# Division, residual, projection and next table of each block inside the attention runs, and three banks of sums in place of four

**Profiler page.** How to read it: one execution, slowest core, us unless ns; L and a number is a source line. 1 busy time by engine, 2 the same in 40 slices (tenths; PEclk the granted TensorE clock), 3 DMA queues, 4 the chain that set the end, 5 groups by cost and what they waited for, 6 DMA issues and landing times. The chain is left out here.

```text
span 7453.6 us, 106044 instructions
## 1 busy us (share of the span) xinstructions
PE 5117.6 (69%) x16862; PEld 2947.9 (40%) x16862; DVE 4254.7 (57%) x11359; ACT 2953.5 (40%) x11888; POOL 4775.7 (64%) x5023
## 2 busy tenths in 40 slices
PE   2987777777777746667675666665666664667776
PEld 1444444443333323444443444433443433333333
DVE  3125555554444466767765677764677766444444
ACT  0320000000000047777775777774777774100000
POOL 0017777767777727777736777762777772577777
PEclk9997777777777777777776777787778777776666
DMA  3444444433333334444424444443444441333333
GB/s 107 149 143 118 118 118 118 117 101 105 106 106 106 106 117 132 137 134 134 135 82 120 134 134 134 137 113 122 134 134 134 137 134 48 98 112 112 112 111 106
DMA packets 481149, 885.83 MB, mean 119 GB/s; under 512 B 162507, under 2 KB 299637, under 8 KB 480694
## 3 DMA queue, kind: packets, MB, share of 16 engines
q0 software_dynamic: 240176, 662.04, 32.4%
q1 hardware_dynamic: 197264, 176.89, 7.2%
q10 hardware_dynamic: 43254, 41.93, 1.8%
HBM read 775.32 MB, written 102.58 MB: 118 GB/s over the span
## 5 line engine op out<-in xcount | busy, mean ns | idle before, releaser
L461 POOL DMA_INDIRECT rows_a<-table,stage_a x4992 | 4765.7, 955 | 2128.9 <-issue 1089.3
L586 PE MATMUL ps<-rows_a,hot_a 128*128 128x256 f32 (+1 forms) x4992 | 2130.8, 540 | 833.4 <-DMA rows_a<-table,stage_a 570.3
L1615 ACT ACTIVATE rows_a<-rows_a,ex_a 128x64 f32<-128x64 f32 x9984 | 2399.7, 334 | 0.0
L1671 PE MATMUL ps<-rows_a,hot_a 128*128 128x260 f32 x4992 | 1947.1, 512 | 263.0 <-DVE agg L1535 254.7
L549 DVE TENSOR_TENSOR agg<-agg,ps 128x256 f32 (+1 forms) x2496 | 1047.5, 420 | 1481.7 <-PE ps L586 1463.8
L586 PEld LDWEIGHTS ps<-rows_a,hot_a 128*128 128x128 f32 x4992 | 1077.5, 253 | 1800.1 <-DVE agg L549 905.3
L1671 PEld LDWEIGHTS ps<-rows_a,hot_a 128*128 128x128 f32 x4992 | 1019.9, 239 | 574.2 <-issue 439.3
L1535 DVE TENSOR_TENSOR agg<-agg,ps 128x260 f32 x2496 | 1037.6, 416 | 300.4 <-PE ps L1671 113.0
L1660 PE MATMUL ps<-am_a,hot_a 1*128 1x4 f32 x312 | 86.5, 345 | 553.7 <-DVE am_a L1518 553.7
L1804 ACT ACTIVATE root_a<-mv_a,eps 128x1 f32<-128x1 f32 x49 | 14.4, 295 | 1040.7 <-DVE mv_a L1827 1040.7
L1450 DVE TENSOR_TENSOR el_a<-rows_a,mneg 128x64 f32<-128x64 f32 x156 | 41.8, 268 | 651.3 <-DMA rows_a<-table,stage_a 651.3
(11 more groups left out here) (276 smaller groups left out, 3891.0 us busy)
## 6 DMA issues: line engine op xcount, KB each, us to landing
rows_a<-table,stage_a POOLq DMA_INDIRECT x4992, 2.8
dstt_a<-dloc_dram SPq DMA_DIRECT2D x156, 512.0 KB
table<-ob SPq DMA_DIRECT2D x50, 1024.0 KB, 4.4
table<-obg SPq DMA_DIRECT2D x149, 130.0 KB, 2.0
x_dram<-cur ACTq DMA_DIRECT2D x1, 6400.0 KB, 28.4
cur<-x_dram ACTq DMA_DIRECT2D x1, 6400.0 KB, 31.2
table<-ob SPq DMA_DIRECT2D x50, 128.0 KB, 1.7
table<-ob_a ACTq DMA_DIRECT2D x49, 128.0 KB
```

The costliest lines, as they stand in the source:

```text
L461: nc.gpsimd.indirect_dma_start(out=rows[:, j, 0:width], out_offset=None, in_=table, in_offset=bass.IndirectOffsetOnAxis(ap=stage[:, j:j + ...
L586: nc.tensor.matmul(ps[n % banks][:, 0:width], hot[:, m % nbuf, j, :], rows[:, n % RING, :], start=True, stop=True).then_inc(step_done, 1)
L1615: ins = nc.scalar.mul(a, a, ex[:, k % GV, s, h:h + 1])
L1671: nc.tensor.matmul(ps[j % banks][:, 0:W4], hot[:, j, :], rows[:, k % GV * UG + j, :], start=True, stop=True).then_inc(step_done, 1)
```

**Starting point.**

| what | before |
|---|---|
| time, median of three runs (lowest to highest) | 7459.04 us (7442.75 to 7459.76) |
| the profiled execution: its time, its span | 7455.44 us, 7453.6 us |
| busy in the span: PE, PE weight load | 5117.6 us (69%), 2947.9 us (40%) |
| VectorE, ScalarE, GpSimd | 4254.7 us (57%), 2953.5 us (40%), 4775.7 us (64%) |
| row gathers on GpSimd (L461) | 4992, 955 ns each |
| mean granted TensorE clock | 0.768 |

**Computes.**

```python
def _gat_layer(h, W, al, ar, src, dst, residual):
    feat = (h @ W).reshape(N, H, D)
    el = jnp.sum(feat * al[None], axis=-1)
    er = jnp.sum(feat * ar[None], axis=-1)
    e = jax.nn.leaky_relu(el[src] + er[dst], NEG_SLOPE)
    m = jax.ops.segment_max(e, dst, num_segments=N)
    m = jnp.where(jnp.isfinite(m), m, jnp.zeros_like(m))
    ex = jnp.exp(e - m[dst])
    den = jax.ops.segment_sum(ex, dst, num_segments=N)
    a = ex / jnp.maximum(den[dst], 1e-09)
    out = jax.ops.segment_sum(a[:, :, None] * feat[src], dst, num_segments=N)
    if residual:
        out = out + h.reshape(N, H, D)
    return jax.nn.relu(out).reshape(N, H * D)
...
h = _gat_layer(x, W0, al0, ar0, src, dst, residual=True)
h = _gat_layer(h, W1, al1, ar1, src, dst, residual=True)
h = _gat_layer(h, W2, al2, ar2, src, dst, residual=False)
...
x = _layernorm(x + _L2_gnn_ref(...), axis=-1)
# then, in the last layer
h = x @ W
norm = deg_inv_sqrt[src] * deg_inv_sqrt[dst]
out = jax.ops.segment_sum(h[src] * norm[:, None], dst, num_segments=N)
x = _layernorm(x + out, axis=-1)
```

**Modification.** The stage between two runs is gone. The class `BesideGat` (runs `a2`, `a3`) and the class `BesideLast` (run `a4`) put its work for one block into the batch of the run in which that block's last tile has been summed (`BATCH_OF`), at fixed places between the tiles: on VectorE maximum, reciprocal, division and sum (and in `BesideLast` the layer norm's statistics and scaling, four blocks later, with the roots taken by fours on ScalarE); on TensorE two transposes and two matmuls into the bank `ps[3]`; on ScalarE the copies; on SyncE the store of the next table. What is left of the last blocks follows the last batch. The next layer's weights are loaded and multiplied with `al` and `ar` inside the run too. The sums of the tiles use banks 0 to 2 in turn, not 0 to 3; `dst_t` has two buffers, not three; the splitting of `er` in three parts stands at the head of the run; the SyncE loop is unrolled. The packed block numbers (`packed`, `four_blocks`) are gone.

```diff
+    slot_bank = ps[3]
+    BATCH_OF = {-(-done_by(i) // UG): i for i in range(NB)}
+    LAG = 4
+    OUTS = 4
+    def next_attention(n):
+        class BesideGat:
...
+            def dve(self, dve, k, at):
...
+                i = BATCH_OF.get(k)
+                if i is None:
+                    return
+                by_head = agg[:, i, :].rearrange("p (h w) -> p h w", h=H)
+                if at == 3:
+                    dve.wait_ge(self.added, self.banks + done_by(i))
+                    if i:
+                        dve.wait_ge(self.weighed, i)
+                    nc.vector.tensor_scalar(self.rd[:], by_head[:, :, DH:DH + 1].rearrange("p h o -> p (h o)"), 1e-9, None,
+                                            ALU.max).then_inc(self.most, 1)
+                elif at == 4:
+                    dve.wait_ge(self.most, i + 1)
+                    nc.vector.reciprocal(self.rd[:], self.rd[:]).then_inc(self.inverse, 1)
+                elif at == 5:
+                    dve.wait_ge(self.inverse, i + 1)
+                    if i:
+                        dve.wait_ge(self.joined, i)
+                    nc.vector.tensor_tensor(heads(self.part[:]), by_head[:, :, 0:DH],
+                                            self.rd[:].unsqueeze(2).to_broadcast([P, H, DH]), ALU.mult).then_inc(self.weighed, 1)
+                elif at == 7:
+                    dve.wait_ge(self.weighed, i + 1)
+                    if n == 0:
+                        if i == 0:
+                            dve.wait_ge(self.moved, 16)
+                        nc.vector.tensor_tensor(cur[:, i, :], self.part[:], cur[:, i, :], ALU.add).then_inc(self.joined, 1)
+                    else:
+                        nc.vector.scalar_tensor_tensor(out=cur[:, i, :], in0=cur[:, i, :], scalar=0.0, in1=self.part[:],
+                                                       op0=ALU.max, op1=ALU.add).then_inc(self.joined, 1)
+            def turn(self, pe, i):
+                pe.wait_ge(self.joined, i + 1)
+                if i:
+                    pe.wait_ge(self.taken, i)
+                nc.tensor.transpose(slot_bank[:, 0:P], cur[:, i, 0:P], ident[:])
+                nc.tensor.transpose(slot_bank[:, P:2 * P], cur[:, i, P:D], ident[:]).then_inc(self.turned, 1)
+            def times(self, pe, i):
+                pe.wait_ge(self.xt_ready, i + 1)
+                if i == 0:
+                    pe.wait_ge(self.weights, 4)
+                for h in range(2):
+                    mm = nc.tensor.matmul(slot_bank[:, 0:D + 2 * H], self.xt[:, h, :], self.w[:, h, :], start=h == 0,
+                                          stop=h == 1)
+                mm.then_inc(self.mm_done, 1)
+            def pe(self, pe, k, at):
+                i = BATCH_OF.get(k)
+                if i is None:
+                    return
+                if at == 9:
+                    self.turn(pe, i)
+                elif at == 13:
+                    self.times(pe, i)
+            def copy_xt(self, act, i):
+                act.wait_ge(self.turned, i + 1)
+                if i:
+                    act.wait_ge(self.mm_done, i)
+                nc.scalar.activation(self.xt[:].rearrange("p h e -> p (h e)"), slot_bank[:, 0:2 * P],
+                                     ACT.Relu).then_inc(self.xt_ready, 1)
+            def copy_out(self, act, i):
+                u = i % OUTS
+                act.wait_ge(self.mm_done, i + 1)
+                if i >= OUTS:
+                    act.wait_ge(self.stored[u], 16 * (i // OUTS))
+                nc.scalar.copy(heads(self.ob[:, u, :])[:, :, 0:DH], heads(slot_bank[:, 0:D]))
+                nc.scalar.copy(heads(self.ob[:, u, :])[:, :, DH:DH + 1].rearrange("p h o -> p (h o)"), slot_bank[:, D:D + H])
+                nc.scalar.copy(er_all[:, i, :], slot_bank[:, D + H:D + 2 * H]).then_inc(self.taken, 1)
+            def act(self, act, k, at):
+                if at == 7 and BATCH_OF.get(k - 1) is not None:
+                    self.copy_out(act, BATCH_OF[k - 1])
+                elif at == UG and BATCH_OF.get(k) is not None:
+                    self.copy_xt(act, BATCH_OF[k])
+            def sp(self, sp, k):
+                i = BATCH_OF.get(k)
+                if i is None:
+                    return
+                to = tables[2 + n][bass.ds(place_of(sp, i, 0, (NB - 1) * P), P), :]
+                sp.lower_ap_dma(to)
+                sp.wait_ge(self.taken, i + 1)
+                sp.dma_start(to, self.ob[:, i % OUTS]).then_inc(self.stored[i % OUTS], 16)
+            def dve_last(self, dve):
+                for at in (3, 4, 5, 7):
+                    self.dve(dve, KG, at)
+            def pe_last(self, pe):
+                self.turn(pe, NB - 1)
+                self.times(pe, NB - 1)
+            def act_last(self, act):
+                if BATCH_OF.get(KG - 1) is not None:
+                    self.copy_out(act, BATCH_OF[KG - 1])
+                self.copy_xt(act, NB - 1)
+                self.copy_out(act, NB - 1)
+            def sp_last(self, sp):
+                for u in range(OUTS):
+                    sp.wait_ge(self.stored[u], 16 * -(-(NB - u) // OUTS))
+        return BesideGat
...
+    class BesideLast:
...
+        def dve(self, dve, k, at):
+            before = BATCH_OF.get(k - 1)
+            if at == 0 and before is not None and before % LAG == LAG - 1:
+                self.invert(dve, before // LAG)
+            i = BATCH_OF.get(k)
+            if i is None:
+                return
+            by_head = agg[:, i, :].rearrange("p (h w) -> p h w", h=H)
+            if at == 1 and i >= LAG:
+                self.normalise(dve, i - LAG)
...
+            elif at == 8:
+                dve.wait_ge(self.joined, i + 1)
+                if i:
+                    dve.wait_ge(self.spread, i)
+                nc.vector.bn_stats(self.st6[:], cur[:, i, :]).then_inc(self.stats, 1)
+            elif at == 11:
+                dve.wait_ge(self.stats, i + 1)
+                nc.vector.bn_aggr(self.mv[:, i, :], self.st6[:]).then_inc(self.spread, 1)
...
+        def invert(self, dve, g):
+            dve.wait_ge(self.rooted, g + 1)
+            nc.vector.reciprocal(self.rstd[:, self.group(g)], self.root[:, self.group(g)]).then_inc(self.scale, 1)
+        def normalise(self, dve, j):
+            dve.wait_ge(self.scale, j // LAG + 1)
+            nc.vector.tensor_scalar(cur[:, j, :], cur[:, j, :], self.mv[:, j, 0:1], self.rstd[:, j:j + 1], ALU.subtract,
+                                    ALU.mult).then_inc(self.normed, 1)
+        def roots(self, act, g):
+            of = self.group(g)
+            act.wait_ge(self.spread, of.stop)
+            nc.scalar.activation(self.root[:, of], self.mv[:, of, 1:2].rearrange("p b o -> p (b o)"), ACT.Sqrt,
+                                 bias=eps[:]).then_inc(self.rooted, 1)
...
+        def act(self, act, k, at):
+            i, before = BATCH_OF.get(k), BATCH_OF.get(k - 1)
+            if at == 3 and before is not None and before % LAG == LAG - 1:
+                self.roots(act, before // LAG)
...
+        rest = tuple(range(NB - 1 - LAG, NB))
+        def dve_last(self, dve):
+            full, last = (NB - 1) // LAG - 1, (NB - 1) // LAG
+            self.invert(dve, full)
+            for q, at in zip(self.rest, ((3, 4), (5,), (7, 8), (11,))):
+                self.normalise(dve, q)
+                for a in at:
+                    self.dve(dve, KG, a)
+            self.invert(dve, last)
+            self.normalise(dve, NB - 1)
+        def pe_last(self, pe):
+            pe.wait_ge(self.added, self.banks + S)
+            for q, j in enumerate(self.rest):
+                if q >= 2:
+                    self.times(pe, j - 2, ps[2 + q % 2])
+                self.turn(pe, j, ps[q % 2])
+            for q in (len(self.rest), len(self.rest) + 1):
+                self.times(pe, self.rest[0] + q - 2, ps[2 + q % 2])
+        def act_last(self, act):
+            first = self.rest[0]
+            self.roots(act, (NB - 1) // LAG - 1)
+            self.copy_out(act, first - 1, slot_bank)
+            self.copy_xt(act, first, ps[0])
+            self.copy_xt(act, first + 1, ps[1])
+            self.roots(act, (NB - 1) // LAG)
+            for q in range(len(self.rest)):
+                self.copy_out(act, first + q, ps[2 + q % 2])
+                if q + 2 < len(self.rest):
+                    self.copy_xt(act, first + q + 2, ps[q % 2])
...
+    def aggregate_gat(name, table, beside, of_kind):
...
-        banks = 4
+        banks = 3
...
+        er_parts = sem(f"er_parts_{name}")
+        after = of_kind(c, added, banks, moved)
...
+                nc.vector.memset(whole[:], -BIG).then_inc(borders, 1)
+                part = lambda q: er3[:, :, :, q:q + 1].rearrange("p b h o -> p b (h o)")
+                nc.vector.tensor_copy(part(0), er_all[:]).then_inc(er_parts, 1)
                 nc.vector.tensor_copy(count, iota_f[:]).then_inc(counted, 1)
```

(207 more changed lines are left out.)

78 lines of the change are left out of this document (41 added, 37 removed).

**After the run.** Faster: a run takes 3.6% less time than it did.

| | before | after |
|---|---|---|
| time, median of four runs (lowest to highest) | 7459.4 us (7442.75 to 7461.3) | 7190.0 us (7188.38 to 7192.55) |
| ratio, 95% interval | | 0.9644 (0.9627 to 0.9661) |
| span of the profiled execution | 7453.6 us | 7188.1 us |
| mean granted TensorE clock | 0.768 | 0.792 |

A forecast was written before the change was run, and what follows sets the result against it. GpSimd's row gathers were taken to set the pace. From 7459.4 us before, 309 us off the gaps between runs, less 12 us allowed for batches and function changes, gave 7162 us, range 7135 to 7205.

The forecast's parts named there:

- What stays of each gap: Between runs, of 478.4 us without gathers about 54, 54 and 61 us stay, so 309 us come off.
- the drain: After a run's last gather: about 37 us for the last batches stays in each gap, with 3 us for slower drain.
- The third gap: Ahead of the last aggregation: about 61 us stays, with five blocks and a normalisation behind the run.
- Does the added work fit into the batch?: In each batch: VectorE 1.2, TensorE 2 and ScalarE 1.1 us more should go into 3.7 us to spare.
- The strongest way to a slower kernel: In 156 batches, VectorE and TensorE waits take the spare time and 2.0 us or more: 7470 us; slower 0.02.
- the allowance of 12 us for the batches: In attention runs: 12 us for batches where added work doesn't fit and for Exp/Sqrt changes in the last.
- The function changes on ScalarE for the roots: In the last attention run: changes between Exp and Sqrt on ScalarE, covered by the 12 us allowed.

**Why the prediction was right, and which of its terms was too small.**

**The main cause.** GpSimd's gathers, one every 1.25 us, set the pace of every aggregation run, and between runs none could start until the whole next table stood in DRAM. The change moves the making of that table into the run. The time without a gather ahead of the second and third attention and the last aggregation fell from 139.88 + 146.90 + 191.63 = 478.4 us to 52.48 + 57.14 + 55.56 = 165.2 us. With the last of the three stages alone put back its 191.9 us of idle time returned, and the kernel was 114.1 us slower than one with the whole change (and each new table stored twice) on the same chip. There that gap was 57.7 us, so 134.2 us come from the gap, and 19.5 us go the other way for the gathers that lose time beside the new work (1071.2 against 1051.7 us). So the gain lies in these gaps.

**What stays of each gap** was put at 37 us of drain, about 8 us for the last block, the block ends, 4.4 us of start and 3 us of slower drain: 54, 54 and 61 us, 169 in all. Measured: 52.5, 57.1 and 55.6 us, 165.2 in all. That step held. Of its terms the drain, from the last gather to the last sum, was put at 40 us and took 40.7, 41.3 and 42.1 us. The third gap was put too high: the five last blocks overlap on four engines, and the last of them is in its buffer 7.6 us after the last sum (6117.3 to 6124.9 us). In the first gap the last block goes from the end of its last sum to the end of its last copy in 3.9 us, ahead of its store:

```profile
3862.99 0.43 DVE L1769 TENSOR_TENSOR agg<-agg,ps 128x260 f32 x1 [0.44 <-PE ps L1909]
...
3864.20 0.42 DVE L1279 TENSOR_TENSOR cur<-part_n,cur 128x256 f32<-128x256 f32 x1
...
3865.60 1.19 PE L1296 MATMUL ps<-wg,xt_n 128*128 128x264 f32 x4 [0.47 <-ACT xt_n L1313]
...
3867.14 0.18 ACT L1323 COPY er_all<-ps 128x4 f32<-128x4 f32 x1
```

**Does the added work fit into the batch?** It was said that 1.2 us on VectorE, 2 us on TensorE and 1.1 us on ScalarE a batch go into the 3.7 us that VectorE waits for the gathers. They did: VectorE still waited 3.4 us a batch, and the pauses between gathers stayed at 0.30 us. The strongest way to a slower kernel, TensorE and VectorE held up by three banks and fixed places, at 2.0 us in each of 156 batches, did not come (by its own terms, 312 us on top of 7150 or 7162, it was 7462 to 7474 us and not 7470): three banks in the kernel before gave 1.0002 of its time (0.9992 to 1.0011), though TensorE's waits for a bank rose from 51.2 to 146.3 us in 600 us.

**The term that was mis-sized** is the allowance of 12 us for the batches: the three runs grew by 15.6, 12.8 and 22.5 us, 50.9 us in all. It was argued as waiting, that is as batches that miss their slack. The runs showed another mechanism, which the prediction did not have: the gather instructions themselves got longer, without any wait. The measured 7190 us are 28 us above the forecast of 7162, and in its range (7135 to 7205) by the range's width: of the 39 us that were missing, 4 came back from the gaps and 4 from an earlier start that the prediction did not count. With the divided sums in PSUM, so that the join (`cur` = `cur` + `part`, 128x256) reads one operand from SBUF and not two, the three runs were 11.3, 10.6 and 14.2 us shorter than in the kernel with the whole change and doubled stores on the same chip, and the ratio to before went from 0.9644 to 0.9592. So 36 of the 50.9 us are this one instruction of 0.41 us on VectorE, once a block; the trace of the kernel after has 32.9 us of it in the gathers beside a join, and a gather that the join meets early takes up to 1.49 us instead of 0.95. The gathers pace the kernel, so each of these lengthenings reaches the end. The Trainium skill says it in "SBUF — State Buffer", section "Who interferes with whom": a VectorE instruction with two inputs in SBUF contends with a GpSimd instruction that reads SBUF, since its second input comes through the read interface that the two engines share, and one with at most one input there, outside the 2-port modes, does not. This case's trace agrees for the join, where the two overlap early in a gather: up to 0.54 us longer with two, nothing with one. It does not agree for the division that makes `part` from two inputs in SBUF: 27 times it started 0.17 to 0.29 us behind a gather, and no gather was longer. There the measurement decides: two inputs in SBUF are not enough by themselves, and what sets the two instructions apart stays open.

Of the other 15 us, 5 are one longer gather near the head of each run (4.5, 10.2 and 5.0 us before, 7.3, 10.0 and 7.3 us after). Their cause was not tried; with nothing beside the third attention its long gather still took 6.8 us, so it is not the work of the blocks. The rest is about 10 us. Some 3 us of it need no cause in the change: the three runs that the change leaves alone are also 0.8, 1.1 and 1.2 us longer in the profile of after. What remains was not taken apart by a run; in the third attention the layer norm's scaling adds a further VectorE instruction a block, and the gathers near it are often 0.05 to 0.09 us longer.

**Doubling the stores** of the tables left the time where it was (0.9650 against 0.9644) and the attention runs too (1066.0 and 1068.1 us for the first two, 1067.0 and 1068.1 with single stores on the same chip). So sharing the DMA engines with the new stores costs nothing that can be measured here. The function changes on ScalarE for the roots (a table load of 1.28 us each) stayed in its spare time: VectorE waits 3.6 us a batch for the gathers in the third attention too (187.5 us in 52 batches).

In sum: 313 us off the gaps where 309 were forecast, 51 us given back where 12 were allowed, 4 us from an earlier start and 1 us lost in the last run: a gain of 265.5 us in the spans, where 297 were forecast.

**What to carry to other kernels.**

When one engine's instructions pace a kernel, look first for the stretches in which it issues none, and move the work that holds it back beside it; the room for that is the time the other engines wait for it in a batch, not their idle share. Then price the moved work a second time by what it shares with the pacing engine: with GpSimd issuing indirect DMAs, a VectorE instruction of 0.41 us with both operands in SBUF cost it 0.21 to 0.28 us a time in the mean, and holding one operand in an idle part of a PSUM bank took 36 us off the three runs for a change of a few lines. Look in the trace which instruction it is: another one of the same length with two inputs in SBUF cost 0.01 us a time where it stood.

**What the runs showed of the hardware.**

The loss depends on where in the gather's 0.95 us the VectorE instruction starts. In the second attention a join (the sum of a block's divided sums and the residual, 0.41 us) that started 0.2 us ahead of a gather made it 0.09 us longer, one 0.05 us behind it 0.33, one 0.23 us behind it 0.52; from 0.31 us on there was no loss. (Three joins stood 0.53 us behind a gather that was 0.10 us longer, but it was that also with the join reading PSUM, so this is not the join's.) For the starts 0.2 us ahead, 0.05 us behind and 0.23 us behind, the loss is the end of the join less 0.12 us or so, both counted from the gather's start: 0.21 and 0.09, 0.46 and 0.33, 0.64 and 0.52. A single point in the gather at which it needs what the join holds does not fit both ends, since a join that is over by 0.21 us costs something and one that starts at 0.25 us costs most; the mechanism stays open.

The division just ahead of the join, also 0.42 us with two inputs in SBUF (the second has 4 values a partition, each read 64 times), cost 0.01 us in the mean. The two times it started 0.17 and 0.05 us ahead of a gather in the second attention, the gather was 0.13 and 0.23 us longer, as with a join. From 0.17 us behind a gather on it cost nothing, where a join costs 0.45 us or more up to 0.25 us. A join that always started 0.31 us behind a gather might thus cost nothing; that was not tried.

With a third instruction of two SBUF inputs the loss falls on VectorE: the scaling of a block's sums at the head of a batch (`agg` times `fac_a`, 0.43 us) started 0.02 to 0.04 us ahead of a gather ten times in the three runs. It took 0.48 to 0.50 us each time, and the gather kept its 0.95 us:

```profile
4216.39 0.50 DVE L1760 TENSOR_TENSOR agg<-agg,fac_a 128x260 f32 x1
...
4216.43 0.94 POOL L442 DMA_INDIRECT rows_a<-table,stage_a  x1 [0.30 <-issue]
```

The 10.9 us clearing of `agg` does not hold gathers up by itself: it runs at the head of the last aggregation too, and the gathers beside it there take 0.95 us each.

TensorE's mean granted clock was 0.82 to 0.83 of full speed in the attention runs after and 0.76 to 0.77 before; as the gathers set the pace, none of the gain is put down to it.
